# Folding the first scale into the weights, gelu in a ring of PSUM banks, and the second layernorm's rows on VectorE

## The edit

- The split W1 is multiplied by gamma1 as it is made; beta1 times W1 is added to the bias of the gelu once a layer, by 16 small matmuls of TensorE (`bias_terms`); beta1 + b2 is added once. The transposes of h wait for the normalised h alone, and stand ahead of the contraction of tile 2. `h_bias` is now (h times gamma1) plus that row, two operations of GpSimd.
- The gelu writes into the PSUM bank that it reads; the banks are a ring of four (`z_ps`), and a bank is written again after VectorE's subtraction (before: after the gelu). Banks 2 and 3 also take the transposes of h, and those of the attention weights share the banks of the scores (`st_ps`).
- The leaky relu: ScalarE writes relu(0.8 s) to SBUF, VectorE adds 0.2 s from PSUM, where before it took max(0.2 s, s) from SBUF.
- VectorE scales and shifts in the second layernorm with two passes of four operations, where before it normalised with one pass, and GpSimd scaled and shifted.
- The low part of the state (`x_lo`) is made by GpSimd, where before it was VectorE's.

```diff
@@ -116,10 +117,11 @@
 
         mask_dram = nc.dram_tensor("mask_store", [GROUPS, P, TILES * N], BF16, kind="Internal").ap()
 
-        z_ps = ctx.enter_context(nc.psum_tensor("z_ps", [P, 2, TOK], F32))
+        z_ps = ctx.enter_context(nc.psum_tensor("z_ps", [P, RING, TOK], F32))
         y_ps = ctx.enter_context(nc.psum_tensor("y_ps", [P, TILES, D], F32))
         s_ps = ctx.enter_context(nc.psum_tensor("s_ps", [P, TILES, D], F32))
-        t_ps = ctx.enter_context(nc.psum_tensor("t_ps", [P, 2, TOK], F32))
+        t_ps = z_ps[:, 2:4, :]
+        st_ps = s_ps[:, :, :].rearrange("p (b j) d -> p b (j d)", b=GRAPHS)
 
         top8, next8 = top_lists[:, 0], top_lists[:, 1]
 
...
@@ -313,6 +322,8 @@
                     dst = w_raw[:, k % 2, :].rearrange("p (f d) -> p f d", f=4)
                 if not (isinstance(l, int) and l == 0 and k < 2):
                     wait_alone(sp, w_split, CHUNKS * l + k - 1)
+                if k >= 2:
+                    wait_alone(sp, bias_terms_done, l + 1)
                 sp.dma_start(dst, src).then_inc(w_loaded[k % 2], DMA)
 
             def load_vectors(l0, l1):
...
@@ -456,6 +467,9 @@
                 if not (isinstance(u, int) and u == 0):
                     wait_alone(pool, agg_done, u)
                 nc.gpsimd.tensor_copy(x_hi[:, :, :], unit_state(u)).then_inc(x_hi_done, 1)
+                wait_alone(pool, x_hi_done, u + 1)
+                nc.gpsimd.tensor_tensor(x_lo[:, :, :], unit_state(u), x_hi[:, :, :].bitcast(F32),
...
@@ -465,28 +479,22 @@
                 wait_alone(pool, rstd_done, norm1_index(u) + 1)
                 nc.gpsimd.tensor_tensor(shift1[:, :], neg_mean1[:, :], rstd[:, :], ALU.mult
                                         ).then_inc(shift1_done, 1)
+
+            def gather_bias(l, u):
                 wait_alone(pool, norm1_done, u + 1)
-                nc.gpsimd.tensor_tensor(h[:, :, :], h[:, :, :], row(l, "gamma1"), ALU.mult
+                if not (isinstance(u, int) and u < 2):
+                    wait_alone(pool, res2_done, 2 * (u - 1))
+                hb = h_bias[:, bass.ds(u % 2, 1), :, :].rearrange("p s c d -> p (s c) d")
+                nc.gpsimd.tensor_tensor(hb, h[:, :, :], row(l, "gamma1"), ALU.mult
                                         ).then_inc(gamma1_done, 1)
                 wait_alone(pool, gamma1_done, u + 1)
-                nc.gpsimd.tensor_tensor(h[:, :, :], h[:, :, :], row(l, "beta1"), ALU.add
-                                        ).then_inc(h_done, 1)
-
-            def gather_bias(l, u):
-                wait_alone(pool, h_done, u + 1)
-
-                nc.gpsimd.tensor_tensor(
-                    h_bias[:, bass.ds(u % 2, 1), :, :].rearrange("p s c d -> p (s c) d"),
-                    h[:, :, :], row(l, "b2"), ALU.add).then_inc(h_bias_done, 1)
-
-            def feed_scale(l, t):
-                root(norm2_index(t))
-                wait_alone(pool, norm2_done, t + 1)
-                nc.gpsimd.tensor_tensor(unit_state(t), unit_state(t), row(l, "gamma2"), ALU.mult
-                                        ).then_inc(gamma2_done, 1)
-                wait_alone(pool, gamma2_done, t + 1)
-                nc.gpsimd.tensor_tensor(unit_state(t), unit_state(t), row(l, "beta2"), ALU.add
-                                        ).then_inc(x_ready, 1)
+                nc.gpsimd.tensor_tensor(hb, hb, row(l, "b2"), ALU.add).then_inc(h_bias_done, 1)
+
+            def fold_row_bias(l0, l1):
+
+                at = vec[:, l0:l1, VEC.index("b2"), :]
...
@@ -497,7 +505,7 @@
                     gather_bias(l_next, t + 1)
                 if relu_norm is not None:
                     relu_root(relu_norm)
-                feed_scale(l, t)
+                root(norm2_index(t))
 
             relu_root(0)
             attend(0, True)
...
@@ -586,8 +598,8 @@
                 if not (isinstance(u, int) and u == 0):
                     act.wait_ge(pt_done, u)
                 for c in range(TILES):
-                    ins = nc.scalar.activation(prob[:, c, :], s_ps[:, c, :], ACT.Identity,
-                                               bias=src_b[:, c:c + 1])
+                    ins = nc.scalar.activation(prob[:, c, :], s_ps[:, c, :], ACT.Relu,
+                                               bias=src_b[:, c:c + 1], scale=1.0 - SLOPE)
                 ins.then_inc(edges_done, 1)
 
             def exps(u):
...
@@ -598,13 +610,13 @@
                                                accum_out=row_sum[:, c:c + 1])
                 ins.then_inc(exp_done, 1)
 
-            def transposed_hi(u):
+            def transposed_hi(u, of=st_ps):
                 if not (isinstance(u, int) and u == 0):
                     act.wait_ge(agg_done, u)
                 act.wait_ge(pt_done, u + 1)
                 for b in range(GRAPHS):
                     nc.scalar.activation(pt_hi[:, b, :, :].rearrange("p j i -> p (j i)"),
-                                         t_ps[:, b, :], ACT.Copy).then_inc(pt_hi_done, 1)
+                                         of[:, b, :], ACT.Copy).then_inc(pt_hi_done, 1)
 
             def h_hi(v, base=0):
                 if not base:
...
@@ -623,19 +635,22 @@
                 ins.then_inc(norm1_done, 1)
 
             def gelu(l, t, f):
+                if f == 0:
+                    act.wait_ge(bias_set, l + 1)
                 act.wait_ge(z_done, FB * t + f + 1)
-                if f >= 2:
-                    act.wait_ge(g_split, FB * t + f - 1)
-                nc.scalar.activation(g_raw[:, f % 2, :], z_ps[:, f % 2, :], ACT.Gelu,
+                nc.scalar.activation(z_ps[:, f % RING, :], z_ps[:, f % RING, :], ACT.Gelu,
                                      bias=b1_col[:, bass.ds(l * FB + f, 1)]).then_inc(g_done, 1)
                 act.wait_ge(g_done, FB * t + f + 1)
-                nc.scalar.activation(gt_hi[:, f, :], g_raw[:, f % 2, :], ACT.Copy
+                nc.scalar.activation(gt_hi[:, f, :], z_ps[:, f % RING, :], ACT.Copy
                                      ).then_inc(g_hi_done, 1)
 
             def split_weights(l, chunks):
                 for k in chunks:
                     act.wait_ge(w_loaded[k % 2], DMA * (2 * l + k // 2 + 1))
-                    nc.scalar.activation(weight_chunk(True, k), w_raw[:, k % 2, :], ACT.Copy
+                    if k in W1_CHUNKS:
+                        act.wait_ge(const_loaded, 4 * DMA)
+                    nc.scalar.activation(weight_chunk(True, k), w_raw[:, k % 2, :], ACT.Copy,
+                                         scale=gamma1_col(l, k) if k in W1_CHUNKS else 1.0
                                          ).then_inc(w_hi_done, 1)
 
             def fetch_table(func):
...
@@ -829,10 +845,10 @@
             def expand(t, f):
                 if f == 0:
                     pe.wait_ge(ht_split, KB * (t + 1))
-                if f >= 2:
-                    pe.wait_ge(g_done, FB * t + f - 1)
+                if f >= RING:
+                    pe.wait_ge(g_split, FB * t + f - RING + 1)
                 at = slice(f * P, (f + 1) * P)
-                split_product(z_ps[:, f % 2, :],
+                split_product(z_ps[:, f % RING, :],
                               [(w1_hi[:, k, at], w1_lo[:, k, at], ht_hi[:, k, :], ht_lo[:, k, :])
                                for k in range(KB)]).then_inc(z_done, 1)
 
...
@@ -846,7 +862,17 @@
                 if c % 2:
                     ins.then_inc(y_done, 1)
 
-            def step(t, gathers=True, attends=True, attend_0=False):
+            def bias_terms(l):
+
+                for i in range(2):
+                    pe.wait_ge(w_loaded[i], DMA * (2 * l + 1))
+                for f in range(FB):
+                    for k in range(KB):
+                        ins = nc.tensor.matmul(z_ps[:, 0, f:f + 1], w_raw[:, k, f * P:(f + 1) * P],
+                                               beta1_col(l, k), start=(k == 0), stop=(k == KB - 1))
+                ins.then_inc(bias_terms_done, 1)
+
+            def step(t, gathers=True, attends=True, attend_0=False, biases=None):
                 for f in range(FB):
                     if f == 1 and gathers:
                         transpose_prob(t + 1, (exp_done, t + 2))
...
                         aggregate(t + 1)
                     expand(t, f)
                 contract(t, 0)
+                if biases is not None:
+                    bias_terms(biases)
                 contract(t, 1)
                 if attends:
                     pe.wait_ge(res1_done, t + 2)
                     scores(t + 2, layer_0=attend_0)
+                if gathers:
+                    transpose_h((norm1_done, t + 2))
                 contract(t, 2)
-                if gathers:
-                    transpose_h((h_done, t + 2))
                 contract(t, 3)
+                if biases is not None:
+                    pe.wait_ge(bias_set, biases + 1)
 
             pe.wait_ge(ident_set, 4)
             scores(0, layer_0=True)
+            bias_terms(0)
             transpose_prob(0, (exp_done, 1))
```

(129 more changed lines are left out.)

4 lines of the change are left out of this document (2 added, 2 removed).

## The program it belongs to

```python
for l in range(3):
    si, sj = x @ attn_w[l, :d], x @ attn_w[l, d:]
    scores = si[:, :, None] + sj[:, None, :] + attn_b[l]
    scores = jnp.where(scores >= 0, scores, 0.2 * scores)
    scores = jnp.where(mask, scores, -jnp.inf)
    attn = jax.nn.softmax(scores, axis=-1)
    agg = jnp.einsum('bij,bjd->bid', attn, x)
    h = layernorm(x + agg, g1[l], beta1[l])
    ff = gelu(h @ W1[l] + b1[l], approximate=False) @ W2[l] + b2[l]
    x = layernorm(h + ff, g2[l], beta2[l])
```

## The kernel as it stood

| | |
|---|---|
| time, median of 3 | 1883.96 us |
| span of the profiled execution | 1885.7 us |
| TensorE (PE) busy | 1673.8 us, 89% |
| VectorE (DVE) busy | 1598.9 us, 85% |
| ScalarE (ACT) busy | 1253.4 us, 66% |
| GpSimd (POOL) busy | 1102.0 us, 58% |
| chain that ended last | PE 34%, DVE 32%, issue 13%, ACT 9%, POOL 9% |

### One profiled run, no edit

One profiled execution on the slowest core, in us unless ns is written; L12 is line 12 of the kernel. 1 busy time (PEld: TensorE's weight loads), 2 busy tenths in 40 slices (PEclk: granted clock), 3 DMA queues, 4 the chain that ended last, 5 costly groups with the idle time before them and its releaser, 6 DMA issues.

```text
span 1885.7 us, 35511 instructions
## 1 busy us (share of the span) xinstructions
PE 1673.8 (89%) x10944; PEld 1510.3 (80%) x10944; DVE 1598.9 (85%) x3738; ACT 1253.4 (66%) x2457; POOL 1102.0 (58%) x773
## 2 busy tenths in 40 slices
PE   2899999999989999999999899999999987788783
PEld 2788888888878888888888788888888877777672
DVE  6799999999898888888888888888888768899994
ACT  3677777777676766676666676676767545676673
POOL 2467676767565555656565656565565665656642
PEclk9899999999999999999999999999999998988996
DMA  5211110101010000000000100000000022232201
GB/s 184 67 40 49 35 52 31 56 28 39 7 34 6 11 6 11 11 6 11 6 11 28 57 6 11 6 11 6 11 11 0 0 68 79 70 97 67 89 23 34
DMA packets 54503, 64.72 MB, mean 34 GB/s; under 512 B 2624, under 2 KB 47168, under 8 KB 54336
## 3 DMA queue, kind: packets, MB, share of 16 engines
q1 hardware_dynamic: 54464, 64.25, 10.6%
HBM read 51.66 MB, written 12.58 MB: 34 GB/s over the span
## 4 chain that ended last, share of the span: by engine, by line
PE 34%; DVE 32%; issue 13%; ACT 9%; POOL 9%; DVEq 2%; DMA 1%; POOLq 0%; SPq 0%; ACTq 0%
POOL h L469 4%; PE z_ps L769 4%; DVE prob L1301 4%; POOL h L472 4%; PE z_ps L770 4%; PE z_ps L771 4%; DVE gt_lo L1138 4%; DVE stats L977 4%; DVE prob L1052 3%; DVE h L1119 3%; DVE prob L1094 3%; PE y_ps L769 3%; PE t_ps L804 3%; PE s_ps L769 3%; PE y_ps L770 3%
## 5 line engine op out<-in xcount | busy, mean ns | idle before, releaser
L769 PE MATMUL y_ps<-w_hi,gt_hi 128*128 128x256 f32 x1536 | 449.0, 292 | 32.0 <-DVE gt_lo L1138 32.0
L770 PE MATMUL y_ps<-w_lo,gt_hi 128*128 128x256 f32 x1536 | 435.4, 283 | 0.0
L771 PE MATMUL y_ps<-w_hi,gt_lo 128*128 128x256 f32 x1536 | 434.9, 283 | 0.0
L1138 DVE TENSOR_TENSOR gt_lo<-g_raw,gt_hi 128x512 fp32r<-128x512 f32 x384 | 349.1, 912 | 52.1 <-ACT gt_hi L632 52.0
L629 ACT ACTIVATE g_raw<-z_ps,b_col 128x512 f32<-128x512 f32 x384 | 262.8, 684 | 183.7 <-PE z_ps L771 109.4
L769 PEld LDWEIGHTS y_ps<-w_hi,gt_hi 128*128 128x128 f32 x1536 | 294.4, 192 | 50.2 <-DVE gt_lo L1138 43.8
L769 PE MATMUL z_ps<-ht_hi,w_hi 128*128 128x512 f32 x768 | 309.4, 403 | 13.0 <-DVE ht_lo L1132 8.4
L770 PE MATMUL z_ps<-ht_lo,w_hi 128*128 128x512 f32 x768 | 300.8, 392 | 0.0
L771 PE MATMUL z_ps<-ht_hi,w_lo 128*128 128x512 f32 x768 | 300.1, 391 | 0.0
L770 PEld LDWEIGHTS y_ps<-w_lo,gt_hi 128*128 128x128 f32 x1536 | 295.1, 192 | 1.8
L771 PEld LDWEIGHTS y_ps<-w_hi,gt_lo 128*128 128x128 f32 x1536 | 294.8, 192 | 0.0
(11 more groups left out here) (117 smaller groups left out, 4282.5 us busy)
## 6 DMA issues: line engine op xcount, KB each, us to landing
h_bias<-in_adj SPq DMA_DIRECT2D x19, 512.0 KB, 5.0
state<-in_x SPq DMA_DIRECT2D x16, 512.0 KB, 3.7
mask<-mask_store SPq DMA_DIRECT2D x32, 256.0 KB, 2.6
w_raw<-in_x SPq DMA_DIRECT2D x16, 512.0 KB, 4.4
out_x<-state SPq DMA_DIRECT2D x16, 512.0 KB, 3.3
w_raw<-in_adj SPq DMA_DIRECT2D x13, 512.0 KB, 4.5
w_raw<-in_w SPq DMA_DIRECT2D x12, 512.0 KB, 4.0
mask_store<-mask SPq DMA_DIRECT2D x16, 256.0 KB, 4.3
```

The costliest lines, as they stand in the source:

```text
L769: nc.tensor.matmul(out_ap, l_hi, r_hi, start=(first and n == 0), stop=False)
L770: nc.tensor.matmul(out_ap, l_hi, r_lo, start=False, stop=False)
L771: ins = nc.tensor.matmul(out_ap, l_lo, r_hi, start=False, stop=(last and n == len(pairs) - 1))
L1138: nc.vector.tensor_tensor(gt_lo[:, f, :], g_raw[:, f % 2, :], gt_hi[:, f, :].bitcast(F32), ALU.subtract).then_inc(g_split, 1)
```

## Expected

TensorE was taken to bound the three layers. Ended waits gave 50 us off over 48 units, bias matmuls cost a guessed 8, the start and passage to the last layer gave about 10: 1832 us, range 1803 to 1858.

## Timing with the edit

Change in run time: +12.3%.

The changed kernel takes 2114.91 us (2114.69 to 2115.77): 1.1229 times the time before, interval 1.1214 to 1.1245. It is 231 us slower, where 52 us faster was forecast.

What follows compares the result with a forecast made beforehand.

Steps and rivals of the forecast that it cites:

- the low part of the state moves off VectorE as well: VectorE in the layers: this move, with the cheaper leaky relu and gelu low parts, pays for the second layernorm's second pass.
- about 1400: Leaky relu on VectorE: from 2789 ns with SBUF input to about 1400 from PSUM, taken as two times 681.
- 681 for a low part: Gelu's low parts on VectorE: 902 ns from SBUF, 681 from PSUM, 8 x 0.22 = 1.8 us a unit less.
- The way to the other side: Second layernorm's two passes delay blocks 3 to 7; TensorE waits 1.5 us more a unit, about 1950 us; slower: chance 0.04.
- the second was priced at about 1.7: Second layernorm on VectorE: its second pass costs 1.7 us a unit, priced by the 407 ns or so of its first.
- The waits that the prediction named: TensorE, 200 to 1400 us: beta1 25.2 us goes, gelu's low parts 24.7 about halves, a free bank 3.1 goes.
- The last layer stays as it was: Last layer, after the three layers: forecast to stay as it is, with no gain or loss.
- The bound behind the forecast: TensorE in the three layers: at most its idle time can be won, some 70 us over 1440 us.

## Afterwards

### Why the prediction was wrong

**The cause.** The changed kernel took 2114.91 us, the one before 1883.96. It became 231 us slower because GpSimd's passes (low part of the state, h times gamma1, plus the row bias) moved to the moment in which VectorE multiplies the state by the attention rows. Before, GpSimd first waited for the normalised h, and its first pass started at 918.23 us in the unit read, after the last product had started at 917.51 and run for 0.42. After the change the state's cast and low part stand ahead of the passes over h in GpSimd's order and wait for no h: GpSimd's long passes run from 1017.48 to 1025.29, and three of the four source products (the state times the row of attention weights of the source nodes) take 2.6 us where they took 0.42. With one wait added, so that GpSimd starts when those products are done and the work is otherwise the same, the kernel took 1792.58 us, 0.9494 (0.9456 to 0.9531) of the kernel before: 322 us less than the changed kernel, and 92 less than the one before (1884.51 us beside this run).

The Trainium skill, "SBUF — State Buffer", section "Who interferes with whom", says that a VectorE instruction with two inputs in SBUF contends with a GpSimd instruction that reads SBUF, that the one which comes second blocks until the first is done, and that one with at most one input there, outside the modes that use both ports, does not contend. This trace agrees: the long products have both inputs in SBUF and end 0.28 or 0.29 us after the pass they met; with GpSimd held back, the leaky relu with one input in PSUM takes 1.23 us and the subtractions from PSUM 681 ns beside its passes.

**How 7 us of VectorE became TensorE's time.** ScalarE's edge scores need the sums of these products; the high part of the transposed h stands behind them on ScalarE, its low part behind the row maximum on VectorE, and TensorE cannot start the next unit without both. In the units read, a unit takes 30.60 us before (first residual at 906.38 and 936.98), 35.06 after (edge scores at 1026.04 and 1061.10), and 28.47 with GpSimd held back (first residual at 1028.73 and 1057.20). Others of the changed kernel take 34.8 to 37.3. The 6.6 us between the last two, times 48, is 316 us; up to the last source product of the third layer (1696.2 and 1379.0 us) the two kernels differ by 317. Of the 6.6, 4.72 are TensorE's wait. Most of the rest is its clock, as the stretches of that unit in the changed kernel show:

```profile
1026.60:1031.36 4.76, 0.04 (x1) 0.00 (x0) 4.00 (x6) 4.67 (x12) 0.00 (x0) 1.00 0.00 0
1031.36:1034.00 2.64, 2.64 (x8) 1.99 (x9) 2.40 (x9) 2.41 (x7) 0.00 (x0) 0.59 0.00 0
1034.00:1036.00 2.00, 2.00 (x11) 1.92 (x10) 0.69 (x1) 1.66 (x3) 1.26 (x2) 0.68 0.00 0
1036.00:1040.00 4.00, 4.00 (x21) 3.38 (x20) 2.47 (x5) 3.52 (x7) 0.00 (x0) 1.00 0.00 0
```

After 4.7 us of idling the granted clock is 0.59 and then 0.68 (mostly the level of 1.2 GHz) for some 4.6 us, and 1.00 before and after. By estimate from these two rows, 2.64 x 0.41 + 2.00 x 0.32 = 1.7 us of work at the full clock are lost. The slow clock is a consequence: with the wait gone, it is 1.00 in most stretches.

**The step that failed.** The prediction counted "the low part of the state moves off VectorE as well" as a gain, and put nothing in its sum for GpSimd's making it. It did not ask when those passes would run and beside which VectorE operations. With the low part put back on VectorE and all else of the change kept, the kernel took 1821.99 us (one run): this one move turns a gain of 62 us into a loss of 231.

The warning was in the rows it used. The leaky relu took 2789 ns in the layers; the same line, with its inputs in SBUF as well, took 1221 in the last layer (1600 to 1800 us):

```profile
L1094 DVE SCALAR_TENSOR_TENSOR prob<-prob 128x1024 f32<-128x1024 f32 x10 | 12.2, 1221 | 1.3 <-ACT prob L726 1.1
```

And of gelu's eight low parts in a unit, 902 ns in the mean, most took under 0.7 us from SBUF too. The prediction read both means as the price of SBUF against PSUM ("about 1400" for the leaky relu from PSUM, 681 for a low part). In the unit read before the change, the long ones end after a GpSimd pass:

```profile
908.81 2.50 DVE L1138 TENSOR_TENSOR gt_lo<-g_raw,gt_hi 128x512 fp32r<-128x512 f32 x1
...
911.89 0.67 DVE L1138 TENSOR_TENSOR gt_lo<-g_raw,gt_hi 128x512 fp32r<-128x512 f32 x1
...
921.33 3.01 DVE L1094 SCALAR_TENSOR_TENSOR prob<-prob 128x1024 f32<-128x1024 f32 x1 [2.00 <-ACT prob L589]
```

```profile
908.36 2.40 POOL L488 TENSOR_TENSOR state<-state,vec 128x1024 f32 x1 [0.16 <-POOL state L485]
...
920.88 2.38 POOL L472 TENSOR_TENSOR h<-h,vec 128x1024 f32<-128x1024 f32 x1 [0.24 <-POOL h L469]
923.20 2.03 POOL L458 CAST x_hi<-state 128x1024 fp32r x1
```

The low part ends at 911.31, 0.55 us after its pass (910.76), and the leaky relu at 924.34, 1.08 after its own (923.26): a little under what each takes alone (0.67 and 1.22). So the high means were the price of meeting GpSimd's passes, and the collision was already in the kernel before.

**The way to the other side was the wrong one.** The prediction feared that the second layernorm's two passes on VectorE delay the low parts of gelu, so that TensorE waits for a bank: 1950 us. With the second layernorm put back as before and the rest of the change kept, the kernel took 2115.85 us (one run), so these passes are not the loss. With both of them kept and GpSimd held back, TensorE has no listed wait for a bank of the ring between 200 and 1400 us, so the feared wait does not come. In the changed kernel each pass takes 1.67 us; the second was priced at about 1.7.

**What was right, though small.** The waits that the prediction named did go: between 200 and 1400 us TensorE's wait for the shift by beta1 (25.2 us) is in no list any more, that for the low parts of gelu fell from 24.7 to 0.5. The last layer stays as it was (416.1 us before, 417.8 after, 416.4 with GpSimd held back). With GpSimd held back, which is not the kernel that was forecast, the gain is 92 us where 52 were forecast. The bound behind the forecast, that at most TensorE's idle time of some 70 us can be won, does not hold: up to the last source product of the third layer 90.6 us are gone (1469.6 to 1379.0), 1.9 a unit. Records of matmuls overlap (283 ns long, with 115 to 120 between starts), so a short wait need not show as idle time, or shows too short: the wait for gelu's low parts in the unit read before is listed with 0.63 us, and the two starts around it are 0.91 apart, 0.79 more than 0.12. How much of the difference this makes in all was not measured.

### What to carry to other kernels

Before work is moved to an idle GpSimd, look in the timeline at what VectorE does while the moved pass will run. Here a pass of 2.4 us cost little beside operations that read PSUM, and as much as 2.2 us for each operation with two SBUF inputs, or small cast, that stood on the chain. Work that is taken out of GpSimd's queue also moves forward what stands behind it; one wait on the chain's own semaphore puts it back behind the chain (here 322 us). And where an untouched line of the program has a new mean duration, or one line has two in two parts of a kernel, look at what runs beside it before looking at what was changed.

### What was not expected of the hardware

- The hold does not depend on the size of the operation. With the second layernorm put back, a cast of four elements a row, 0.17 us when free, took 2.28 beside a GpSimd pass that ended 0.02 us before it; a `tensor_scalar` of four elements took 2292 ns on average in the kernel with the low part on VectorE, against 229 before. The Trainium skill, "SBUF — State Buffer", section "Who interferes with whom", says that copies, casts and `tensor_scalar` can enter modes that use both ports, and then contend. The runs agree in that these two were held; in which mode they ran, no run here shows.
- GpSimd's passes grew longer too where the two met. In the unit read before the change, its cast of the state began at 923.20, beside the leaky relu that ran until 924.34, and took 2.03 us (2037 ns on average); after the change it no longer runs beside it and takes 1032 ns on average. In the unit read after the change, the second pass for h_bias began 0.02 us after the third product and took 2.65 us, where it took 2.40 with GpSimd held back.
- In the later part of the 16 one-column products for the gelu's bias (32 records of matmuls), and for some 5 us after them, TensorE's granted clock was low, though its rows show no idle time. In the kernel with GpSimd held back they start at 970.05 us and last 4.47; the clock falls to 0.66 and then 0.50, the level of 1.2 GHz, and is back at 1.00 from 980. Why it fell, no run here shows. By stretch:

```profile
968.00:970.00 2.00, 2.00 (x19) 2.00 (x18) 2.00 (x10) 0.64 (x2) 1.41 (x3) 1.00 0.00 0
...
972.00:974.00 2.00, 2.00 (x15) 2.00 (x14) 0.78 (x6) 2.00 (x4) 0.92 (x1) 0.66 0.00 0
974.00:976.00 2.00, 2.00 (x10) 2.00 (x11) 2.00 (x2) 1.00 (x1) 1.85 (x2) 0.50 0.00 0
976.00:978.00 2.00, 2.00 (x12) 2.00 (x11) 2.00 (x1) 0.00 (x0) 2.00 (x2) 0.50 0.55 190
...
980.00:982.00 2.00, 2.00 (x19) 1.93 (x18) 0.45 (x1) 0.83 (x3) 1.76 (x2) 1.00 0.77 249
```
